# Attention and quantised FFN on 8 cores: shorter normalisation, another order of the first loads, another split of the last heads

### What does this kernel compute?

```python
def _layernorm(x, axis=-1, eps=1e-05):
    m = jnp.mean(x, axis=axis, keepdims=True)
    v = jnp.var(x, axis=axis, keepdims=True)
    return (x - m) / jnp.sqrt(v + eps)
...
    q, k, v = (query @ w + b, in 16 heads of 128)
    logits = einsum('bthd,bThd->bhtT', q, k) * rsqrt(128) - 1e10 * (1 - causal mask)
    attn = einsum('bhtT,bThd->bthd', softmax(logits), v)
    out = attn @ w_o + b_o
...
    x = x + attention(_layernorm(x))
    x = x + quant_dequant(_layernorm(x)) @ quant_dequant(weight).T    # blocks of 128, e4m3
```

### Which lines change?

- The reciprocal root of a normalisation is formed in fewer VectorE steps: with std from ScalarE and r = 1/std, it is 2/((var + eps) r + std), by a second reciprocal, in place of a Newton step. For the core's own rows the factor 2 moves to the scale of the transposed copy.
- The roots and reciprocals of the row groups 3 and 4 are taken together (4 instead of 5 such steps).
- GpSimd begins the low part of the first query weight only after the own rows are normalised.
- The first 512 rows of x are issued in front of the first key weight; the later loads wait for other ones than before.
- The two groups of 16 transposes without use (`i`, line 695) are gone.
- The last quad's heads are taken as four heads of the first 128 rows, then two and two heads of the last 128 rows (three parts instead of two).
- The totals of the last unit are copied after its weighted sums instead of in front.
- The last product goes to two PSUM banks, one for each block, each with its own signal.
- The orders of the steps on all four engines are new.

```diff
@@ -25,6 +25,8 @@
...
+NORMS = 4
...
@@ -35,7 +37,6 @@
...
-WARM_MORE = 16
...
@@ -79,6 +80,7 @@
...
+ATTENDED = [(n, p) for n in range(QUADS - 1) for p in range(2)] + [(QUADS - 1, p) for p in range(3)]
...
@@ -98,34 +100,34 @@
...
-PE_ORDER = ("oiqquixxuuuxxqSSSxxSqSSxxtSSmSSuuSSSSSSSSVVuuVtSmVVSSSSrVtSSVVVVVVmVSSSSSSVVVVVSSraaSSSppVtVmpVVVpqq"
...
-            "VVVpppVarVVVpVpVVVVVwVVVzrfappzf")
-DVE_ORDER = ("nlonqlnnqulyuuxxnuxxlMlMMMMqMMxMxqxMtMxMBBMBMLLBMLMBLMLMMMMMMMMuuuutMBBBBBLBcMMBMcMMMMrBBLtLMLMLLBLB"
...
-             "aeMMMatBBpBLLBLpccppBLBBLBaLrBBBLLpLpLZBZBZLZLZZZLZRZwRRRRccrfappZZZRZRZRZRZRZZf")
-ACT_ORDER = ("dGGoGGqdquhdxdxuuhuxxdjqhChCCxCxqCxxCCCEEHCHCEHECHCEHCCCCuCCuuuCEEHHcEsHcCEEHCCCHEEHEECCHHEHEEHEHHEH"
...
-             "HEsHEcCHcECHEHCCCEHEEHHEEHHEHEHEHEEHHEECHECCCCHsHccFCCCCCCaaCCEEHHEHsccEHEHEaHEEHHEEHEHHEEHkHDwsccza"
+PE_ORDER = ("oqquxxuuuxxqqSSxxSSSxxSStSmuuSSSSSSSSSSVVuuVtVmVSSSSrSVtSSSSSSSSmSVVVVVVVVVVVVSSSaSrVtamVppVpVVpqqVu"
...
+            "rpppVVaVrVppVVVVVwVVVVzfaarppzf")
+DVE_ORDER = ("nlonlqynnquluxuxnuxlxqMqMMMMxxMMMxxtMMMBBBBMLMLMLMBLMLMMMMMMMMuuuutBBBBcMcMMLLMMBBrMMMLLBtLMLMBMBBMB"
...
+             "BaeBLBeLpLrcpceppBBBBBLLarBLLBeLLBLBBpLLLpZwZZZRZRZRZRZRZccfaarppZZZZRZRZRZRZRZf")
+ACT_ORDER = ("dGGoGGdqhquxxduuhuxxdjqhqChxxCCCxxCCCCEEHHECHCECHCEHCCCCuuCCuusccEEHHCCEEHHCECHCEEHCCECEECECECEEEHEE"
...
+             "EHHCEEHCECHCEEECCEHsCcCcEEECHECEHEEEHCEHCHCHCHHHHHHHsccFCCCaaEHEHEHcscEEHHaEEHHEEHHEHEHEEHHkwDcczsaa"
...
@@ -310,8 +312,8 @@
 
 
 
-        def end_bank(r):
-            return score[:, r, :]
+        def end_bank(b):
+            return score[:, b, 0:DM]
 
         def quant_bank(r):
             return score[:, HALVES, r * DM:(r + 1) * DM]
@@ -321,14 +323,18 @@
 
             if n < QUADS - 1:
                 return part_[:, 2 * p:2 * p + 2, :]
-            return part_[:, :, p * P:(p + 1) * P]
+            if p == 0:
+                return part_[:, :, 0:P]
+            return part_[:, 2 * p - 2:2 * p, P:OWN]
 
         def pieces(n, p):
 
 
             if n < QUADS - 1:
                 return [(2 * p + i, slice(0, OWN), i * OWN) for i in range(2)]
-            return [(e, slice(p * P, (p + 1) * P), e * P) for e in range(QUAD)]
+            if p == 0:
+                return [(e, slice(0, P), e * P) for e in range(QUAD)]
+            return [(2 * p - 2 + i, slice(P, OWN), i * P) for i in range(2)]
 
         def seg_cols(bank, seg):
 
@@ -372,10 +378,16 @@
                 return y[:, :, :]
             return x_rows[:, GROUP * (k - 1):GROUP * k, :]
 
+        def norm_tiles(first, last):
+
+            tiles = slice(0, HALVES) if first == 0 else slice(HALVES + GROUP * (first - 1), HALVES + GROUP * last)
+            return [t[:, tiles, :] if len(t.shape) == 3 else t[:, tiles] for t in first_norms]
+
         def norm_scratch(k):
-
-            tiles = slice(0, HALVES) if k == 0 else slice(HALVES + GROUP * (k - 1), HALVES + GROUP * k)
-            return [t[:, tiles, :] if len(t.shape) == 3 else t[:, tiles] for t in first_norms]
+            return norm_tiles(k, k)
+
+        def norm_steps(k):
+            return norm_tiles(k, k if k < NORMS - 1 else GROUPS)
 
 
         @block.sync
@@ -403,14 +415,14 @@
             load_first(1)
             sp.wait_ge(own_loaded, 16)
             sp.dma_start(column[:, :], columns).then_inc(column_loaded, 16)
+            load_rows(0)
+            sp.wait_ge(first_loaded[0], 16)
             load_first(2)
             load_first(3)
-            sp.wait_ge(first_loaded[0], 16)
-            load_rows(0)
-            sp.wait_ge(first_loaded[2], 16)
+            sp.wait_ge(x_loaded[0], 16)
             load_rows(1)
             sp.dma_start(base[:, 0:P], key_no.broadcast_to([P, P])).then_inc(constants_loaded, 16)
-            sp.wait_ge(x_loaded[0], 16)
+            sp.wait_ge(first_loaded[2], 16)
             load_rows(2)
             load_rows(3)
             sp.dma_start(bo_rows[:, :], b_o.rearrange("(a n) -> a n", a=1).broadcast_to([P, DM])).then_inc(bo_loaded, 16)
@@ -457,6 +469,9 @@
                 else:
                     hi, lo = (t[:, 2 * half:2 * half + 2, :].rearrange("p h n -> p (h n)") for t in (hi, lo))
                 if k < FIRST_WEIGHTS:
+                    if k == 0:
+
+                        pool.wait_ge(h_done, 1)
                     pool.wait_ge(first_hi_done, k + 1)
                     pool.tensor_tensor(lo, first_raw[:, k * COLS:(k + 1) * COLS], hi.bitcast(F32), ALU.subtract).then_inc(weight_split, 1)
                     return
@@ -597,7 +612,7 @@
 
                 split_read("t", v)
                 if v == 0:
-                    pe.wait_ge(norm_done, GROUPS)
+                    pe.wait_ge(norm_done, 2 * (NORMS - 1))
                 if v > 0:
                     pe.wait_ge(sub_done, seg_no(v, 0))
                 for e in range(QUAD):
@@ -637,7 +652,7 @@
             def attended(n, p):
 
                 weights_there("v", n)
-                units = HALVES * n + (p + 1 if n == QUADS - 1 else HALVES)
+                units = UNITS - 1 if (n, p) == (QUADS - 1, 0) else HALVES * (n + 1)
                 pe.wait_ge(c_lo_done, DC * units)
                 bank = bank_for("a", n, p)
                 for e, rows, at in pieces(n, p):
@@ -651,7 +666,7 @@
 
                 weights_there("o", n)
                 r, pair = divmod(k, 2)
-                split_read("a", n, r if n == QUADS - 1 else 1)
+                split_read("a", n, 1 if n < QUADS - 1 else max(k - 1, 0))
                 bank = bank_for("p", n, k)
                 rows = slice(r * P, (r + 1) * P)
                 for i in range(2):
@@ -683,18 +698,13 @@
 
                 split_read("w", "weight")
                 pe.wait_ge(quant_t_done, r + 1)
+                need(pe, result_done, r)
                 for b in range(DC):
                     rows = yq_t[:, b, r * P:(r + 1) * P]
-                    pe.matmul(end_bank(r)[:, b * DM:(b + 1) * DM], rows, wf_t_hi[:, b, :], start=True, stop=False)
-                    mm = pe.matmul(end_bank(r)[:, b * DM:(b + 1) * DM], rows, wf_t_lo[:, b, :], start=False, stop=True)
-                mm.then_inc(ffn_done, 1)
-
-            def warm(_):
-
-                for _ in range(WARM_MORE):
-                    pe.transpose(score[:, 0, 0:P], ident[:, :], ident[:, :])
-
-            step = {"i": warm, "o": own, "x": transposed, "q": query, "u": keyed_query, "S": scores, "t": top, "m": max_shift,
+                    pe.matmul(end_bank(b), rows, wf_t_hi[:, b, :], start=True, stop=False)
+                    pe.matmul(end_bank(b), rows, wf_t_lo[:, b, :], start=False, stop=True).then_inc(ffn_done, 1)
+
+            step = {"o": own, "x": transposed, "q": query, "u": keyed_query, "S": scores, "t": top, "m": max_shift,
                     "V": weighted, "r": sums, "a": attended, "p": projected, "w": ffn_weight,
                     "z": quantised, "f": ffn}
 
@@ -708,15 +718,15 @@
         @block.scalar
         def _(act):
             def deviation(k):
-                act.wait_ge(var_done, k + 1)
+                act.wait_ge(var_done, k + 1 if k < NORMS - 1 else GROUPS + 1)
                 if k == 0:
                     act.wait_ge(eps_done, 1)
-                _, moments, std, *_ = norm_scratch(k)
+                _, moments, std, *_ = norm_steps(k)
                 act.activation(std, moments[:, :, 1], ACT.Sqrt, bias=eps_col[:, :]).then_inc(std_done, 1)
 
             def rows(g):
 
-                act.wait_ge(norm_done, g + 1)
+                act.wait_ge(norm_done, 2 * min(g + 1, NORMS - 1))
                 *_, rstd, shift = norm_scratch(g + 1)
                 for i in range(GROUP):
                     row = norm_rows(g + 1)[:, i, :]
@@ -732,7 +742,7 @@
 
             def own(_):
                 filled(act, "o", "own")
-                act.activation(own_t_hi[:, :, :].rearrange("p c n -> p (c n)"), shared_bank("o", "own"), ACT.Copy, scale=SCALE)\
+                act.activation(own_t_hi[:, :, :].rearrange("p c n -> p (c n)"), shared_bank("o", "own"), ACT.Copy, scale=2 * SCALE)\
                    .then_inc(bank_hi_done, 1)
 
             def transposed(g, c):
@@ -766,7 +776,8 @@
                 if n > 0:
                     act.wait_ge(bank_filled, shared_after("p", n - 1, 2 * HALVES - 1))
                 dst = head_part(head_hi, n, p)
-                act.activation(dst, shared_bank("a", n, p).rearrange("p (h q) -> p h q", h=dst.shape[1]), ACT.Copy)\
+                src = shared_bank("a", n, p)[:, 0:dst.shape[1] * dst.shape[2]]
+                act.activation(dst, src.rearrange("p (h q) -> p h q", h=dst.shape[1]), ACT.Copy)\
                    .then_inc(bank_hi_done, 1)
 
             def keyed_query(n, c, p):
@@ -810,6 +821,9 @@
                 act.wait_ge(pv_done, fill_no(v, last_fill(v)) + 1)
                 if v > 0:
                     act.wait_ge(bank_filled, shared_after("r", v - 1))
+                if v == UNITS - 1:
+
+                    act.wait_ge(c_lo_done, DC * UNITS)
```

(73 more changed lines are left out.)

### What did one profiled run look like?

One profiled execution on the slowest core, in us unless ns is written; L12 is line 12 of the kernel. 1 busy time (PEld: TensorE's weight loads), 2 busy tenths in 40 slices (PEclk: granted clock), 3 DMA queues, 4 the chain that ended last, 5 costly groups with the idle time before them and its releaser, 6 DMA issues.

```text
span 318.4 us, 6386 instructions; the slowest of 8 cores (311.3 to 318.4 us)
## 1 busy us (share of the span) xinstructions
PE 293.3 (92%) x1811; PEld 267.3 (84%) x1811; DVE 227.3 (71%) x501; ACT 171.3 (54%) x325; POOL 86.1 (27%) x86
## 2 busy tenths in 40 slices
PE   7767999899999999999999999999999998998832
PEld 7757988799988899988898899998888997888731
DVE  3588789848998456799447856499686859995263
ACT  3276956645976452479336723397566327663200
POOL 1529979723000007072400066000000080400000
PEclk9797999999999999999999999999999999999675
DMA  5872122313000001122200013000000011000000
GB/s 145 220 156 68 30 75 65 78 57 102 0 0 2 1 3 33 35 66 67 81 21 2 0 36 115 20 1 1 2 0 20 16 37 33 0 3 1 16 2 16
DMA packets 10643, 12.95 MB, mean 41 GB/s; under 512 B 880, under 2 KB 8048, under 8 KB 10608
## 3 DMA queue, kind: packets, MB, share of 16 engines
q1 hardware_dynamic: 10336, 12.27, 14.3%
q10 hardware_dynamic: 272, 0.26, 0.3%
HBM read 12.26 MB, written 0.26 MB: 39 GB/s over the span
## 4 chain that ended last, share of the span: by engine, by line
PE 86%; DVE 6%; issue 4%; ACT 2%; DMA 1%; DVEq 0%; ACTq 0%
PE product L505 32%; PE score L505 31%; PE shared L505 15%; PE max_rows L604 1%; PE shared L593 1%; PE shared L634 1%; DMA y<-x_own 1%; PE score L585 1%; PE score L695 1%; PE product L529 1%; DVE logits L905 1%; ACT c_hi L820 1%; DVE logits L885 1%; DVE y L1023 1%; DVE ht_lo L871 0%
## 5 line engine op out<-in xcount | busy, mean ns | idle before, releaser
L795 ACT ACTIVATE logits<-score 128x512 f32<-128x512 f32 (+1 forms) x72 | 40.8, 573 | 55.1 <-DVE largest L979 43.3
L505 PE MATMUL score<-u_hi,ht_hi 128*128 128x512 f32 (+3 forms) x192 | 66.5, 347 | 1.4 <-ACT logits L795 1.4
L505 PE MATMUL product<-p_hi,h_hi 128*128 128x512 f32 (+3 forms) x192 | 66.0, 344 | 0.4 <-DVE c_lo L871 0.4
L505 PE MATMUL score<-u_lo,ht_hi 128*128 128x512 f32 (+3 forms) x192 | 65.2, 340 | 0.0
L505 PE MATMUL product<-p_lo,h_hi 128*128 128x512 f32 (+3 forms) x192 | 65.2, 339 | 0.0
L505 PE MATMUL score<-u_hi,ht_lo 128*128 128x512 f32 (+3 forms) x192 | 65.1, 340 | 0.0
L505 PE MATMUL product<-p_hi,h_lo 128*128 128x512 f32 (+3 forms) x192 | 65.1, 340 | 0.0
L979 DVE TENSOR_TENSOR largest<-score,largest 128x512 f32<-128x512 f32 (+7 forms) x88 | 45.7, 520 | 20.5 <-PE score L585 9.8
L998 DVE TENSOR_TENSOR p_lo<-logits,p_hi 128x512 fp32r<-128x512 f32 (+1 forms) x72 | 50.0, 711 | 8.1 <-ACT p_hi L806 7.8
L799 ACT ACTIVATE logits<-logits 128x512 f32<-128x512 f32 (+1 forms) x72 | 41.8, 601 | 24.6 <-DVE logits L993 24.5
L993 DVE TENSOR_TENSOR logits<-logits,max_rows 128x512 f32<-128x512 f32 (+3 forms) x96 | 45.9, 522 | 8.0 <-PE max_rows L604 8.0
(11 more groups left out here) (141 smaller groups left out, 487.8 us busy)
## 6 DMA issues: line engine op xcount, KB each, us to landing
logits<-x SPq DMA_DIRECT2D x4, 512.0 KB, 5.7
raw<-w_v SPq DMA_DIRECT2D x8, 256.0 KB, 3.8
raw<-w_o SPq DMA_DIRECT2D x8, 256.0 KB, 2.7
raw<-w_q SPq DMA_DIRECT2D x6, 256.0 KB, 3.6
raw<-w_k_t SPq DMA_DIRECT2D x6, 256.0 KB, 2.8
base<-w_v_last SPq DMA_DIRECT2D x4, 256.0 KB, 3.4
logits<-w_q SPq DMA_DIRECT2D x2, 256.0 KB, 5.0
logits<-w_k_t SPq DMA_DIRECT2D x2, 256.0 KB, 5.2
```

The lines of the kernel that those rows point to most:

```text
L505: mm = pe.matmul(dst, lhs[a], rhs[b], start=start and i == 0, stop=stop and i == 2)
L795: act.activation(logit_cols(v, f), score_bank(v, f)[:, 0:fill_width(v, f)], ACT.Copy).then_inc(copied, 1)
```

### How fast was the old version?

| | us |
|---|---|
| median of 3 runs | 318.93 (318.26 to 319.3) |
| the profiled execution | 320.05 |
| its span on the slowest core (7) | 318.4 |
| spans of the eight cores | 311.3 to 318.4 |
| TensorE busy | 293.3 (92% of the span) |
| VectorE busy | 227.3 (71%) |
| ScalarE busy | 171.3 (54%) |
| GpSimd busy | 86.1 (27%) |
| first normalisation: two small VectorE steps (lines 902, 903), start to start | 0.27 |
| second `head_lo` of the front (line 939) in the chain | at 22.99 |
| TensorE's granted clock, 8 to 16 us | 0.79 |
| 256-column matmuls of the front, start to start | 0.12, or 0.21 from 23.8 to 26.8 |
| two `x` loads of 512 KB, issued from | 6.51 |

### Did it help?

The kernel now needs 0.54% more time.

The change made the kernel slower: 320.45 us (median of 20 runs) against 318.52 us for the kernel before (20 runs), a ratio of 1.0054 with a 95% interval of 1.0031 to 1.0077. The forecast was 314.4 us. The profiled execution took 320.23 us, with a span of 318.7 us on core 5. That single pair of profiles (320.05 and 320.23 us) differs by less than the medians do; what follows leans on all eight cores of each, and on the spans of the timed runs: the mean core took 314.8 us before and 316.5 us after, the slowest of the eight 317.1 and 318.9 us (medians). The spans of the kernel before are from the 16 runs beside the first four experiments; beside the last four, on another chip, they were 315.4 and 317.9 us. Ratios and spans leave out executions in which one half of the chip ran longer at a lower clock or the time was over 1.5% above the fastest.

A forecast was written before the change was run, and what follows sets the result against it. TensorE was taken as nearly always busy from 32 us on, so gains lie mainly at the two ends: 2.5 (front) + 1.4 (tail) + 0.6 (order) = 4.5 us off 318.93, giving 314.4 us, range 311.0 to 318.2.

The forecast's parts named there:

- the gain of 2.5 us in the front: Front, before 32 us: shorter row work on VectorE and no warming were to save 2.5 us, net of later loads.
- a gain of 0.6 us: Between 262 and 272 us: the new order of steps may fill part of TensorE's idle 1.2 us, put at 0.6 us.
- The own rows normalised 2.2 us earlier: First normalisation: with GpSimd held back, two subtractions fall from 2.71 to about 0.75 us and a 0.27 us step goes.
- The 2.96 us of warming transposes saved: Front: 16 warming transposes, 2.96 us of the chain, go, so the first query products start some 3 us earlier.
- Fewer small steps let the low part of the second query product (head_lo) through earlier: Front, head_lo at 22.99 us: six small steps instead of eight and three statistics groups instead of four save time; no separate size.
- which takes some of it back: Front: rows 512 on are issued only after the first have landed, which costs part of the gain; no separate size.
- The tail: 1.4 us forecast: Kernel end: totals' copy off the chain (0.49 us), smaller last split (0.4 us), first half of final addition overlapped (0.49 us).
- The way in which it would end slower: Front: missing warming lets the clock fall, 48 products cost 4.3 us, later key weights add; about 320.5 us, chance 0.09.

The follow-up runs named there:

- the first four experiments: Changed kernel with middle step order put back (1.0245), q and u before mask and statistics (1.0049), both (1.0203), warming transposes back (1.0101); ratios to the kernel before.
- the last four: Changed kernel with all old step orders (0.9978), also old load order (0.9936), two y additions earlier (1.0071), mask late (1.0026); ratios to the kernel before.

### Why was the prediction wrong?

The forecast was a gain of 4.5 us, to 314.4 us; the kernel became 0.54% slower, 320.45 against 318.52 us. The steps that failed are the gain of 2.5 us in the front, of which nothing came, and the new step orders, which were given a gain of 0.6 us and no cost in the long middle where TensorE is busy.

**The main cause.** The change is three things in one, and two of them cost. With the step orders of all engines and the order of the first loads put back, and the rest of the change kept (shorter norms, GpSimd held back, no warming, three parts of the last heads, two banks, totals last), the kernel took 0.9936 of the time of the kernel before, about 2.0 us less. With the step orders alone put back it took 0.9978, so the new order of loads costs about 1.3 us, give or take 1.1 us (measured under the old step orders). The whole change took 1.0054, so the new step orders cost the difference to 0.9978, about 2.4 us (the two intervals combined by their squares: between 0.3% and 1.2%; each ratio is to the kernel before on the same chip). 1.3 and 2.4 us set against a gain of 2.0 us: that is the 1.7 us by which it became slower. That the two together cost 1.2% is well beyond the noise; how they share it is less sure.

**Where the step orders cost.** 1.4 us of it lies between 64 and 256 us. There the time that TensorE lost between its matmuls, beyond their issue time, was 6.5 us (6.4 to 6.6 on all eight cores), against 5.1 us with the old orders in the same code and 4.8 us in the kernel before. TensorE waited for VectorE's additions to y twice there, for 0.75 us on every core; in the kernel before, and with the old orders, for less than 0.1 us. On core 5 (start, length, engine, line and operation; in brackets the idle time before it and what ended it):

```profile
136.71 0.36 PE L520 MATMUL shared<-own_t_hi,wq_hi 128*128 128x256 f32 x1 [0.23 <-DVE y L1034]
...
138.88 0.35 PE L520 MATMUL shared<-own_t_hi,wq_hi 128*128 128x256 f32 x1 [0.52 <-DVE y L1034]
```

Both orders put two query products right behind the fourth projection, on the banks that the additions of the third and the fourth projection have to free. With the old orders the third's additions were done 2.8 us before the first query product (core 5), and the fourth's followed it at once. With the new orders the third's stand behind a remainder (p_lo, the low part of the exponentials) and the fourth's behind two subtractions; and GpSimd now splits value weights beside them, where it was idle with the old orders. Core 5 of the changed kernel:

```profile
133.75 1.29 POOL L459 TENSOR_TENSOR wv_lo<-raw,wv_hi 128x512 fp32r<-128x512 f32 x1
134.02 1.56 DVE L1009 TENSOR_TENSOR p_lo<-logits,p_hi 128x512 fp32r<-128x512 f32 x1
135.50 1.06 DVE L1034 SCALAR_TENSOR_TENSOR y<-shared,inverse,y 128x256 f32<-128x256 f32 x2
136.48 1.28 DVE L1004 TENSOR_TENSOR logits<-logits,max_rows 128x512 f32<-128x512 f32 x2
137.67 1.07 DVE L1034 SCALAR_TENSOR_TENSOR y<-shared,inverse,y 128x256 f32<-128x256 f32 x2
```

The remainder takes 1.56 us here and 0.69 us where GpSimd is idle. Over the whole kernel the 64 remainders of this size took 49.4 us with the new orders and 46.4 us with the old ones in the same code (medians of cores). No run takes this apart from the order itself; moving the additions ahead of the remainder and the subtractions only moved the wait to the next product, and the kernel took 1.0071 of the time of the kernel before. From 256 us on another 0.4 us is lost, on the cores whose clock stays up (14.1 to 14.3 us against 13.7 us). There TensorE waits for y twice, 1.4 us in sum, where with the old orders it waits 0.8 us for y and 0.35 us for c_lo, the low part of a weighted sum. The prediction had granted the new order 0.6 us of gain at 262 to 272 us because TensorE was idle there; it read an idle place as one that a new order would fill, and asked nothing of the places that had no idle time. The place was not filled (TensorE busy for 8.82 us of these 10 us before, for 8.63 us after), and the term had the wrong sign.

**The front: 2.5 us forecast, none measured.** Three steps of it failed.

- *The own rows normalised 2.2 us earlier, as GpSimd no longer works beside them.* The pair of subtractions fell from 2.71 to 0.74 us, as forecast. But 2.71 us was the reading of the slowest core. By core, the kernel before had its first query product at 11.0 to 13.9 us, and the collision with GpSimd on four of eight cores only: on core 7 in the pair, on the cores 1, 2 and 5 in the small steps in front of it (core 1, kernel before):

```profile
6.50 2.49 POOL L461 TENSOR_TENSOR wq_lo<-logits,wq_hi 128x512 fp32r<-128x512 f32 x2 [4.59 <-ACT wq_hi L731]
6.75 1.05 DVE L902 TENSOR_SCALAR logits<-logits 128x2 f32<-128x2 f32 x1
7.90 1.10 DVE L903 TENSOR_TENSOR logits<-logits 128x2 f32<-128x2 f32 x1
9.12 0.73 DVE L905 TENSOR_SCALAR logits<-y,logits 128x256 f32<-128x256 f32 x2
```

  The median core's first query product came 0.8 us earlier (11.7 to 11.0 us), not 3 us. Held back, GpSimd's subtraction for the low part of the first query weight ran beside VectorE's next steps instead, and TensorE now waited 2.5 to 2.7 us on every core for the low part of the own rows (own_t_lo) or for that of the weight.
- *The 2.96 us of warming transposes saved.* They stood in the chain of the slowest core. Taking them out shortened the wait only where the operands were there; elsewhere it turned into idle time, and the mean granted clock from 0 to 32 us fell from 0.93 to 0.86. Put back, they brought the clock back to 0.93, moved the first scores by 1.2 us in the median of the cores and by 0.2 us in the mean, and made the kernel no faster (1.0101 of the kernel before, from four timed runs).
- *Fewer small steps let the low part of the second query product (head_lo) through earlier.* TensorE's products behind it began no earlier, at 22.2 us against 22.0 us before (medians of cores): it now stood behind a mask that waited for its load and two groups of statistics, on core 5 until 23.90 us. This was not the sole holdup either. With it and the first remainder of a key product moved in front of the mask, TensorE's wait for it fell from between 1.4 and 7.1 us, by core, to 0.6 us or less, a wait of 5.7 us or more for a later remainder of the key products took its place, and the time stayed (1.0049 of the kernel before, against 1.0054). The prediction had named the later loads as a cost "which takes some of it back" and put no number on it; it was some 1.3 us of time. The code alone, with old orders and old loads, had its first scores at 30.4 us against 31.1 us in the kernel before (means 30.7 and 30.8 us), so little of the 2.5 us was there even without the costs.

**The tail: 1.4 us forecast, 1.7 us measured.** From the end of the last weighted product to the end of the kernel, the shortest four cores, which keep their clock longest, took 22.1 us before and 20.4 us after; the mean of all eight fell from 23.0 to 21.6 us. With the old orders in the changed code the shortest were at 20.4 us too, so the code did this: the totals copied later, the halved split of the last heads and the two banks, which were not taken apart. (By the prediction's own numbers the split is worth 0.48 us, not 0.4 us.)

**The way in which it would end slower** was named as a fall of the clock, with 320.5 us. That the number was met is luck, as the cause was another: the clock fell a little, but with the warming back the kernel was no faster, while the step orders and loads put back, still without the warming and with a mean granted clock of 0.85 from 0 to 32 us, made it 3.7 us faster than the changed kernel (320.45 and 316.72 us; by the two ratios 1.2%).

What stays open: which load of the new order costs the 1.3 us (the loads were put back as one), and a part of the orders' 2.4 us. The two stretches above hold 1.8 us of it, and in the one profile of each kernel the new orders lost 0.7 us less than the old ones from 0 to 32 us (16.6 against 17.3 us), so the traces account for some 1.1 us.

### What carries over to other kernels?

Where one engine is never idle for 190 us, a new order of steps can win back little there (here at most the 4.8 us lost between matmuls) and may cost: before crediting it with a gap, look at who frees the buffers of the steps that it brings together, how busy that engine is in that stretch, and what GpSimd now does beside it. Read a wait that a term of the sum rests on in all eight cores; a collision that takes 2 us on the slowest one may be absent on half of them. When a change is several edits in one, take the new order and the new code apart: here the code alone was worth 2.0 us, and the orders hid it.

### What did the runs show of the hardware?

**A small VectorE step can last as long as GpSimd's.** On core 5 of the changed kernel the cast of 128x16 took 2.22 us and ended with GpSimd's h_lo (18.12 + 2.22 = 20.34 against 17.97 + 2.34 = 20.31 us). On six of the eight cores it took 0.16 to 0.18 us. Steps of 128x2 took 1.05 and 1.10 us beside wq_lo, 0.17 us otherwise. The remainder p_lo, with both inputs in SBUF, took 1.56 us where GpSimd's wv_lo had begun 0.27 us before it, and 0.69 us alone. The Trainium skill ("SBUF — State Buffer", section "Who interferes with whom") says that VectorE shares a port pair with GpSimd, that a cast and a tensor_scalar can enter a mode in which whoever issues first has the pair for the whole instruction and "the other fully blocks", and that a step with two SBUF inputs contends with a GpSimd step that reads SBUF. For the cast the trace agrees, with the two ends above; for p_lo too, as it ended 0.54 us after wv_lo (135.58 against 135.04 us).

**The end comes in two lengths.** In the kernel after, the stretch behind the last weighted product took 20.4 us on four cores and 22.2 to 23.2 us on the other four; in the kernel before it took 22.1 to 22.8 us on six cores and 25.0 to 25.2 us on two. The granted clock (column before the last two) from 298 to 302 us was half speed, 1.2 GHz, on core 0, one of the long ones, and full on core 6, one of the short ones, in this order:

```profile
298.00:302.00 4.00, 3.61 (x17) 3.24 (x17) 0.94 (x3) 0.77 (x2) 0.00 (x0) 0.50 0.03 9
```

```profile
298.00:302.00 4.00, 1.67 (x12) 1.49 (x12) 2.19 (x7) 0.00 (x0) 0.00 (x0) 1.00 0.00 0
```

On core 0 it was full from 290 to 294 us, 0.81 from 294 to 298 us and half from there on: it fell about 1 us after a pause of 1.34 us in which TensorE waits for u_hi (until 295.0 us). Core 6 had the same pause (until 293.4 us) and kept its clock until 302 us; why only one of them fell stays open. As the slowest core gives the time, 2 us more in this stretch on one core can move the result by more than most of the terms that were argued over.
